# Alternating the two column halves in the v projection and the attention sums of the last stage

## The chip, the cores and the metric

The kernel runs on one core of a Trainium2 chip. The metric is device time in microseconds (us) of that core, the median of several runs of the same program. TensorE multiplies (PE; its weight loads are listed as PEld), VectorE (DVE), ScalarE (ACT) and GpSimd (POOL) do the element-wise work, SyncE (SP) issues the DMAs.

## The reference, cut to what matters

A small vision tower over 64 images of 196 tokens with width 192: patches are embedded, then a linear-attention block, a ternary feed-forward block, a softmax attention block across the images, and a quantized feed-forward block follow, each with a residual. The change lies in the third of these blocks' attention, where the sequence is the 64 images and the batch the 196 tokens:

```
T, B, E = x.shape                      # 64 images, 196 tokens, 192
q = (x @ Wq.T + bq) * SCALING
k = x @ Wk.T + bk
v = x @ Wv.T + bv                      # 12 heads of 16
scores = jnp.einsum('bqd,bkd->bqk', q, k)
probs = softmax(scores)
attn = jnp.einsum('bqk,bkd->bqd', probs, v)
return attn.transpose(1, 0, 2).reshape(T, B, E) @ Wout.T + bout
```

## The kernel before

The program has three stages, one after the other: phase_a (embedding and linear attention), phase_b (ternary feed-forward) and phase_c (softmax attention and quantized feed-forward in one fused loop). Only phase_c is touched. It works on 98 tiles of 128 rows; a tile holds two tokens (b = 0, 1) of 64 images each. Two tiles make a couple, and 49 couples pass through a software pipeline: one turn of `body` handles, for i = 0 (the first tile) and i = 1 (the second tile), the steps of several tiles and couples at different depths (s0 to s4 are tiles, d[3] and d[4] couples of the feed-forward part). Each engine runs the same `body` in its own fixed order, and semaphores tie the engines together; the loop's back edge comes after every two couples.

In TensorE's order a tile has these steps, by lines of the profile: scores (1933), transposes of the attention result (1942), q (1904), output projection (1953), k (1904), transposes of y, the normalised input (1966), transposes of the probabilities (1977), v (1896) and the attention sums (2035). The second tile carries the feed-forward part as well: the down projection (1993) and the transposes of its input xq (2004) stand ahead of v, and the up projection (1912) stands around the attention sums, two thirds ahead of them and one third behind.

For v, `project_v` is called twice, o = 0 and o = 1. The out partitions 64 * o to 64 * o + 64 are one half of the array's columns; the half o = 0 gets its four matmuls first (two tokens b, two pieces k of the contraction), then o = 1 its four. For the attention sums the half is the token b: six matmuls (pairs of heads) for b = 0, then six for b = 1. The operands are 32-bit floats, and the trace holds two records for each such matmul.

On the other engines, VectorE adds the bias to k (2287), clips the hidden layer g (2231), adds the bias to v (2315, after v), takes the reciprocal and divides the attention sums (2323 and 2326, after the sums), and normalises y (2262). GpSimd adds a bias (2166), scales and rounds the clipped hidden layer (2171, 2172) and takes the inverse root for y (2142, 2143), in this order. ScalarE copies y (2080), the probabilities (2087) and xq (2094) out of PSUM and runs the gelu (2102).

Of the kernel before, what the change touches and what calls it, by code (L numbers as in the profile page):

```python
# [33 lines left out]
KT = 2  # L34
# [24 lines left out]
def reuse(eng, done, n, bufs=2):  # L59

    if isinstance(n, int) and n <= bufs:
        return
    eng.wait_ge(done, n - bufs)
# [1644 lines left out]
def phase_c(nc, t, src, dst, bank, sem, arrived, stored, weights):  # L1708
# [3 lines left out]
    with ExitStack() as ctx:  # L1712
        def sb(name, shape, dt=F32):
            return ctx.enter_context(nc.sbuf_tensor("c_" + name, shape, dt))

        def s(name):
            return sem("c_" + name)

        S = IMAGES
        B = 2  # L1720
        PAIRS = H // 2
        N2 = 256
        W = weights
        ident, w_q, w_k, w_v, w_out, b_qk, b_v, b_out = W.ident, W.w_q, W.w_k, W.w_v, W.w_out, W.b_qk, W.b_v, W.b_out
# [10 lines left out]
        y_t = sb("y_t", [KP, 2, KT, 128])  # L1735
# [31 lines left out]
        o = sb("o", [128, 2, D])  # L1767
# [11 lines left out]
        v_p = bank[3][:, 0:D]  # L1779
# [16 lines left out]
        v_done = s("v_done")  # L1796
# [47 lines left out]
        def tiles(couples, i):  # L1844

            def tile(at):
                c = couples[-(at // 2)]
                return (2 * c[0] - 1 + at % 2, at % 2) if c else None

            return [tile(i - k) for k in range(5)]  # L1850

        def v_buffer(couples, i, stage):

            return 2 * couples[-((i - stage) // 2)][1] + (i - stage) % 2
# [32 lines left out]
        def _(pe):  # L1887
# [1 line left out]
            pe.wait_ge(prepped, 1)  # L1889
            pe.wait_ge(v_preset, 2)  # L1890

            def project_v(n, p, o):

                for b in range(B):
                    for k in range(KT):
                        last = pe.matmul(v_p[64 * o:64 * o + 64, b * 96:(b + 1) * 96],  # L1896
                                         y_t[:, p, k, 64 * b:64 * b + 64], w_v[:, k, o, :],
                                         start=(k == 0), stop=(k == KT - 1))
                return last

            def project_qk(n, p, w, to, done):
                for g_ in range(HG):
# [13 lines left out]
            def body(*d):  # L1916
                for i in range(2):
                    s0, s1, s2, s3, s4 = tiles(d, i)
                    if s2:
                        n, p = s2  # L1920
# [3 lines left out]
                        for j in range(4):  # L1924
# [5 lines left out]
                            for g_ in range(HG):  # L1930
                                for b in range(B):
                                    cols_ = slice(64 * b, 64 * b + 64)
                                    last = pe.matmul(bank[4 + j][cols_, g_ * S:(g_ + 1) * S], q_t[rws, p, g_, cols_],  # L1933
                                                     k_t[rws, p, g_, cols_], start=True, stop=True)
                            last.then_inc(s_done, 1)
                    if s4:
                        n, p = s4
# [3 lines left out]
                        for k in range(KT):  # L1941
                            last = pe.transpose(at_p[:, k, :], a[:, k * KP:(k + 1) * KP], ident[:])  # L1942
# [6 lines left out]
                    if s4:  # L1949
                        n, p = s4  # L1950
                        pe.wait_ge(at_copied, n)
                        for k in range(KT):
                            last = pe.matmul(out_p, a_t[:, k, :], w_out[:, k, :], start=(k == 0), stop=(k == KT - 1))  # L1953
# [5 lines left out]
                    if s0:  # L1959
                        n, p = s0  # L1960
# [4 lines left out]
                        for k in range(KT):  # L1965
                            last = pe.transpose(yt_p[:, k, :], y[:, k * KP:(k + 1) * KP], ident[:])  # L1966
                        last.then_inc(yt_done, 1)
                    if s3:

                        n, p = s3  # L1970
# [3 lines left out]
                        for half in range(2):  # L1974
                            for j in range(3):
                                pair = half * 3 + j
                                last = pe.transpose(pt_p[half][:, j * 128:(j + 1) * 128],  # L1977
                                                    probs[:, p, 2 * pair:2 * pair + 2, :].rearrange("p a b -> p (a b)"),
                                                    ident[:])
                            last.then_inc(pt_done, 1)  # L1980
                    if i == 1 and d[4]:

                        n, p = d[4]
# [7 lines left out]
                        for c in range(2):  # L1991
                            for j in range(HJ):
                                last = pe.matmul(down_p[:, c, :], hq[:, p, j, c * 128:(c + 1) * 128], q2[:, j, :],  # L1993
                                                 start=(j == 0), stop=(j == HJ - 1))
                        last.then_inc(down_done, 1)
                    if i == 1 and d[3]:

                        n, p = d[3]
# [3 lines left out]
                        for c in range(2):  # L2002
                            for k in range(KT):
                                last = pe.transpose(xt_p[:, k, c * 128:(c + 1) * 128], xq[:, c, k * KP:(k + 1) * KP],  # L2004
                                                    ident_h[:])
                        last.then_inc(xt_done, 1)
                    if s1:

                        reuse(pe, v_ready, s1[0], 1)
                        reuse(pe, mid_ready, s1[0], 3)  # L2010
                        project_v(*s1, 0)
                        project_v(*s1, 1).then_inc(v_done, 1)
                    if i == 1 and d[3]:

                        n, p = d[3]
# [11 lines left out]
                    if s3:  # L2027
                        n, p = s3
                        pe.wait_ge(pt_copied, n * 2)
                        reuse(pe, a_ready, n, 1)  # L2030
                        if s0:
                            pe.wait_ge(yt_copied, s0[0])
                        for b in range(B):
                            for pair in range(PAIRS):
                                last = pe.matmul(o_p[64 * b:64 * b + 64, pair * 34:(pair + 1) * 34],  # L2035
                                                 p_t[:, pair, 64 * b:64 * b + 64],
                                                 v[:, v_buffer(d, i, 3), b, pair].rearrange("p a b -> p (a b)"),
                                                 start=(pair == 0), stop=(pair == PAIRS - 1), skip_group_check=True)
                        last.then_inc(pv_done, 1)
                    if i == 1 and d[3]:  # L2040
                        if s1:
                            pe.wait_ge(k_ready, s1[0])
                        up(2)

            pipeline(pe, COUPLES, 6, body)

        @block.scalar
# [368 lines left out]
```

## Time and profile before

| | us |
|---|---|
| median of 3 runs | 3093.62 |
| lowest and highest run | 3087.57 to 3100.16 |
| the profiled execution | 3090.89 |
| its span | 3089.1 |

In the span TensorE is busy for 2889.6 us (94%), VectorE for 2388.3 (77%), GpSimd for 1698.4 (55%) and ScalarE for 1440.6 (47%). The third stage takes the last third of the span, from about 2100 us on. A row of the timeline merges neighbouring records of one line; its length runs from the first start to the last end, so the last start is the end less the length of one record (0.25 us on line 1896, 0.22 on line 2035).

### The profile page before, as it was taken

What the parts mean: (1) busy time and instruction counts of PE and PEld (TensorE: products, weight loads), DVE (VectorE), ACT (ScalarE), POOL (GpSimd) and SP (SyncE); (2) the same over time, 40 slices, a digit from 0 to 9 for tenths busy, and PEclk for the clock granted to TensorE, in tenths of its full rate; (3) what the DMA queues carried; (4) which work ended last, traced back from release to release, by engine and by line L of the source; (5) the groups of instructions that cost most, each with busy time, mean ns of one, the idle gap of its engine ahead of it and who ended that gap; (6) DMA issues with size and microseconds to landing.
All of it is one profiled execution on the core that took longest, in us unless ns stands there. A gap on an engine that the chain in (4) does not pass through costs nothing. (4 is left out here: it accounts for less than half of the span.)

```text
span 3089.1 us, 82819 instructions
## 1 busy us (share of the span) xinstructions
PE 2889.6 (94%) x28414; PEld 2535.0 (82%) x28414; DVE 2388.3 (77%) x6844; ACT 1440.6 (47%) x3595; POOL 1698.4 (55%) x3513
## 2 busy tenths in 40 slices
PE   5899999999999999999869999996999999999996
PEld 4788888888888888888758888886899999999995
DVE  5888888888888877777746666666688888888885
ACT  2434343434343434343423333331566666666664
POOL 4656565656565656565536666663444444444444
PEclk7999999999999999999979999997899999999997
DMA  3111111111111111111032222210011111111110
GB/s 99 37 41 40 38 41 37 45 34 47 32 47 31 47 32 47 31 47 31 14 79 62 61 61 61 61 54 21 24 34 31 33 31 31 33 33 31 33 31 21
DMA packets 254846, 126.75 MB, mean 41 GB/s; under 512 B 139604, under 2 KB 253012, under 8 KB 254676
## 3 DMA queue, kind: packets, MB, share of 16 engines
q1 hardware_dynamic: 254772, 125.80, 16.0%
q8 instruction: 42, 0.69, 0.1%
q14 instruction: 32, 0.26, 0.0%
HBM read 90.26 MB, written 29.04 MB: 39 GB/s over the span
## 5 line engine op out<-in xcount | busy, mean ns | idle before, releaser
L500 PE MATMUL bank<-a_xf_t,a_w_gu 96*128 96x256 f32 x1568 | 374.0, 382 | 0.7 <-ACT a_xf_t L785 0.7
L500 PEld LDWEIGHTS bank<-a_xf_t,a_w_gu 96*128 96x128 f32 x1568 | 288.5, 191 | 45.3 <-ACT a_xf_t L785 0.9
L1483 ACT ACTIVATE b_gelu<-bank,b_b,b_scale 128x256 f32<-128x256 f32 x294 | 139.5, 570 | 291.8 <-PE bank L1423 291.8
L1448 PE MATMUL bank<-b_w_centred,b_gelu 128*128 128x193 f32 x1176 | 208.0, 333 | 27.4 <-DVE b_h_new L1646 14.9
L1448 PEld LDWEIGHTS bank<-b_w_centred,b_gelu 128*128 128x128 f32 x1176 | 194.3, 192 | 38.0 <-ACT b_gelu L1483 19.7
L558 PE MATMUL bank<-a_w_tok,a_pixels 128*128 128x192 f32 x1176 | 204.6, 331 | 11.8 <-DMA a_pixels<-pixels 9.0
L1010 DVE TENSOR_TENSOR a_scores<-bank,a_mask 128x384 f32<-128x384 f32 x392 | 189.5, 545 | 24.3 <-PE bank L512 24.3
L558 PEld LDWEIGHTS bank<-a_w_tok,a_pixels 128*128 128x128 f32 x1176 | 193.5, 193 | 16.9 <-issue 16.8
L705 ACT ACTIVATE a_up_tanh<-bank 128x256 f32<-128x256 f32 x196 | 75.5, 385 | 261.6 <-PE bank L500 261.6
L721 ACT ACTIVATE a_qk_sq<-bank 128x384 f32<-128x384 f32 x98 | 48.1, 491 | 240.3 <-PE bank L520 240.3
L1904 PE MATMUL bank<-c_y_t,c_w_q 96*128 96x128 f32 x1176 | 151.5, 280 | 0.5 <-ACT c_y_t L2080 0.5
L849 POOL TENSOR_TENSOR a_qk_c<-a_qk_n,a_rows_in 128x192 f32<-128x192 f32 x196 | 117.5, 629 | 62.6 <-DVE a_qk_n L1174 62.6
L512 PEld LDWEIGHTS bank<-a_qk_t 16*128 16x128 f32 x2352 | 109.2, 188 | 48.8 <-issue 26.1
L512 PE MATMUL bank<-a_qk_t 16*128 16x128 f32 x2352 | 144.3, 297 | 5.2 <-ACT a_qk_t L792 4.4
L1904 PE MATMUL bank<-c_y_t,c_w_k 96*128 96x128 f32 x1176 | 149.0, 277 | 0.0
L2102 ACT ACTIVATE c_g<-bank,c_cols 128x256 f32<-128x256 f32 x294 | 144.2, 563 | 9.1 <-PE bank L1912 3.5
L1092 DVE TENSOR_TENSOR a_h<-bank,a_b_tok 128x384 f32<-128x384 f32 x49 | 27.3, 557 | 154.9 <-PE bank L558 154.9
L1904 PEld LDWEIGHTS bank<-c_y_t,c_w_k 96*128 96x128 f32 x1176 | 145.9, 194 | 0.0
L2183 POOL TENSOR_TENSOR c_h_new<-c_o,c_f_hb 128x384 f32<-128x384 f32 x49 | 48.7, 994 | 175.1 <-DVE c_o L2308 175.1
L1904 PEld LDWEIGHTS bank<-c_y_t,c_w_q 96*128 96x128 f32 x1176 | 142.8, 196 | 1.1 <-ACT c_y_t L2080 1.0
L1420 PE MATMUL bank<-b_y_t,b_w 128*128 128x256 f32 x588 | 140.7, 389 | 1.1 <-ACT b_y_t L1493 1.1
L2035 PE MATMUL bank<-c_v,c_p_t 128*64 128x34 f32 x2352 | 138.9, 229 | 0.6 <-ACT c_p_t L2087 0.6
(329 smaller groups left out, 8256.5 us busy)
## 6 DMA issues: line engine op xcount, KB each, us to landing
residual<-a_h_new SPq DMA_DIRECT2D x49, 192.0 KB, 2.1
b_h_in<-residual SPq DMA_DIRECT2D x49, 192.0 KB, 2.5
b_h_res<-residual SPq DMA_DIRECT2D x49, 192.0 KB, 2.5
residual<-b_h_new SPq DMA_DIRECT2D x49, 192.0 KB, 2.0
c_h_in<-residual SPq DMA_DIRECT2D x196, 48.0 KB, 2.1
c_h_res<-residual SPq DMA_DIRECT2D x196, 48.0 KB, 2.1
out<-c_h_new SPq DMA_DIRECT2D x196, 48.0 KB, 1.9
a_pixels<-pixels SPq DMA_DIRECT2D x14, 588.0 KB, 4.5
```

Of the source, the lines that this page charges most:

```text
L500: last = pe.matmul(gu_p[j % 2][:, part * N2:(part + 1) * N2], w_gu[:, k, part, j * 128:(j + 1) * 128], xf_t[:, k, :], start=(k == 0), stop ...
L512: last = pe.matmul(bank[4 + j][:, g * FC:(g + 1) * FC], qk_t[r, p, c, 1, g, :], qk_t[r, p, c, 0, g, :], start=True, stop=True)
L558: last = pe.matmul(tok_p[:, c, :], pixels[:, p, k, c * FC:(c + 1) * FC], w_tok[:, k, :], start=(k == 0), stop=(k == PIX_T - 1))
L705: nc.scalar.activation(up_tanh[:, j, :], gu_p[j % 2][:, 0:N2], ACT.Tanh, scale=0.5)\
L849: last = tt(qk_c[:, c, hs, :], qk_n[:, c, hs, :], rows_in[:, p, c, part * DH:(part + 1) * DH].unsqueeze(1) .broadcast_to([FC, H, DH]), ALU ...
L1010: tt(scores[:, c, j * HG:(j + 1) * HG, :], bank[4 + j][:, 0:HG * FC].rearrange("p (g n) -> p g n", g=HG), mask[:, p, c, :].unsqueeze(1).br ...
L1420: pe.matmul(up_p[j], w1[:, 0, j * 128:(j + 1) * 128], y_t[:, p, 0, :], start=True, stop=False)
L1448: last = pe.matmul(down_p[:, c, :], gelu[:, p, j, c * 128:(c + 1) * 128], w2_c[:, j, :], start=(j == 0), stop=(j == HJ - 1))
L1483: nc.scalar.activation(gelu[:, p, j, :], up_p[j], ACT.Gelu_apprx_tanh, bias=b1[:, j:j + 1], scale=scale[:, 0:1]).then_inc(gelu_ready, 1)
L1904: last = pe.matmul(to[:, g_ * 128:(g_ + 1) * 128], w[:, k, g_, :], y_t[:, p, k, :], start=(k == 0), stop=(k == KT - 1))
L2035: last = pe.matmul(o_p[64 * b:64 * b + 64, pair * 34:(pair + 1) * 34], p_t[:, pair, 64 * b:64 * b + 64], v[:, v_buffer(d, i, 3), b, pair]. ...
L2102: nc.scalar.activation(g[:, p, j, :], up_p[j // 2][:, j % 2 * N2:(j % 2 + 1) * N2], ACT.Gelu, bias=cols[:, 1, j:j + 1], scale=cols[:, 0, j ...
```

## The change

`project_v` takes both halves in one call, and its innermost loop is now over the half o; the semaphore is raised by the last matmul, as before. In the attention sums the loops over the token b and the pair of heads change places, so that b is innermost. The matmuls, their operands, the accumulation within each half and the waits stay as they are.

```diff
@@ -1889,14 +1889,15 @@
             pe.wait_ge(prepped, 1)
             pe.wait_ge(v_preset, 2)
 
-            def project_v(n, p, o):
+            def project_v(n, p):
 
                 for b in range(B):
                     for k in range(KT):
-                        last = pe.matmul(v_p[64 * o:64 * o + 64, b * 96:(b + 1) * 96],
-                                         y_t[:, p, k, 64 * b:64 * b + 64], w_v[:, k, o, :],
-                                         start=(k == 0), stop=(k == KT - 1))
-                return last
+                        for o in range(2):
+                            last = pe.matmul(v_p[64 * o:64 * o + 64, b * 96:(b + 1) * 96],
+                                             y_t[:, p, k, 64 * b:64 * b + 64], w_v[:, k, o, :],
+                                             start=(k == 0), stop=(k == KT - 1))
+                last.then_inc(v_done, 1)
 
             def project_qk(n, p, w, to, done):
                 for g_ in range(HG):
@@ -2008,8 +2009,7 @@
 
                         reuse(pe, v_ready, s1[0], 1)
                         reuse(pe, mid_ready, s1[0], 3)
-                        project_v(*s1, 0)
-                        project_v(*s1, 1).then_inc(v_done, 1)
+                        project_v(*s1)
                     if i == 1 and d[3]:
 
                         n, p = d[3]
@@ -2030,8 +2030,8 @@
                         reuse(pe, a_ready, n, 1)
                         if s0:
                             pe.wait_ge(yt_copied, s0[0])
-                        for b in range(B):
-                            for pair in range(PAIRS):
+                        for pair in range(PAIRS):
+                            for b in range(B):
                                 last = pe.matmul(o_p[64 * b:64 * b + 64, pair * 34:(pair + 1) * 34],
                                                  p_t[:, pair, 64 * b:64 * b + 64],
                                                  v[:, v_buffer(d, i, 3), b, pair].rearrange("p a b -> p (a b)"),
```

TensorE's order around the second tile's steps, before (the names are out<-in by the program's tiles; c_w_v and c_y_t give v, c_v and c_p_t the attention sums, c_xq_t and c_q the up projection):

```order
L1993 MATMUL bank<-c_q,c_hq 128x192 x12
L1999 REGISTER_ALU
L2004 MATMUL bank<-c_ident_h,c_xq 96x128 x4
L1896 MATMUL bank<-c_w_v,c_y_t 64x96 x8
L1912 MATMUL bank<-c_xq_t,c_q 128x256 x8
L2029 REGISTER_ALU
L2035 MATMUL bank<-c_v,c_p_t 64x34 x12
L1912 MATMUL bank<-c_xq_t,c_q 128x256 x4
```

and the same place now:

```order
L1994 MATMUL bank<-c_q,c_hq 128x192 x12
L2000 REGISTER_ALU
L2005 MATMUL bank<-c_ident_h,c_xq 96x128 x4
L1897 MATMUL bank<-c_w_v,c_y_t 64x96 x8
L1913 MATMUL bank<-c_xq_t,c_q 128x256 x8
L2029 REGISTER_ALU
L2035 MATMUL bank<-c_v,c_p_t 64x34 x12
L1913 MATMUL bank<-c_xq_t,c_q 128x256 x4
```

Between the groups nothing moves, and only line numbers shift by one; the eight matmuls of v and the twelve of the attention sums change places inside their own group, which these rows fold into one.

TensorE's order around the first tile's steps, where v and the attention sums stand next to each other, before:

```order
L1966 MATMUL bank<-c_ident,c_y 96x128 x2
L1977 MATMUL bank<-c_ident,c_probs 128x128 x6
L63 REGISTER_ALU
L1896 MATMUL bank<-c_w_v,c_y_t 64x96 x8
L2029 REGISTER_ALU
L2035 MATMUL bank<-c_v,c_p_t 64x34 x12
L1933 MATMUL bank<-c_k_t,c_q_t 64x64 x24
```

and now:

```order
L1967 MATMUL bank<-c_ident,c_y 96x128 x2
L1978 MATMUL bank<-c_ident,c_probs 128x128 x6
L63 REGISTER_ALU
L1897 MATMUL bank<-c_w_v,c_y_t 64x96 x8
L2029 REGISTER_ALU
L2035 MATMUL bank<-c_v,c_p_t 64x34 x12
L1934 MATMUL bank<-c_k_t,c_q_t 64x64 x24
```

Here too the groups keep their places, and the halves alternate inside the two groups of 64 columns. The other engines' orders are unchanged.

## Rows read from the trace of the kernel before

**Rows 1.** Windows view, steady third stage: length, each engine's busy us (records), then shares.
```profile
core 0: us, PE busy (x) PEld busy (x) DVE busy (x) ACT busy (x) POOL busy (x), PEclk, DMA share, GB/s
...
2400.00:2600.00 200.00, 200.00 (x3030) 187.89 (x3028) 163.38 (x530) 132.84 (x281) 95.64 (x153) 1.00 0.13 32
```

**Rows 2.** Groups by line: names, shapes, xcount | busy us, mean ns | idle before us.
```profile
L2035 PE MATMUL bank<-c_v,c_p_t 128*64 128x34 f32 x2352 | 138.9, 229 | 0.6 <-ACT c_p_t L2087 0.6
...
L1896 PE MATMUL bank<-c_w_v,c_y_t 96*64 96x96 f32 x1568 | 126.3, 256 | 0.0
...
L533 PE MATMUL bank<-a_qk_t,a_state 128*128 128x128 f32 x588 | 78.7, 284 | 0.0
...
L527 PE MATMUL bank<-a_scores,a_v_f 128*32 128x128 f32 x2352 | 75.8, 278 | 0.0
```

**Rows 3.** Timeline, first tile: start us, us, engine, line, xcount [idle before].
```profile
2609.71 1.01 PE L1896 MATMUL bank<-c_w_v,c_y_t 96*64 96x96 f32 x13
...
2610.56 0.25 PE L1896 MATMUL bank<-c_w_v,c_y_t 96*64 96x96 f32 x1
...
2610.56 0.28 PE L2035 MATMUL bank<-c_v,c_p_t 128*64 128x34 f32 x2
...
2610.64 0.25 PE L1896 MATMUL bank<-c_w_v,c_y_t 96*64 96x96 f32 x1
...
2610.68 0.22 PE L2035 MATMUL bank<-c_v,c_p_t 128*64 128x34 f32 x1
...
2610.72 0.25 PE L1896 MATMUL bank<-c_w_v,c_y_t 96*64 96x96 f32 x1
...
2610.74 1.13 PE L2035 MATMUL bank<-c_v,c_p_t 128*64 128x34 f32 x20
```

**Rows 4.** Timeline, second tile; the first row is from a window ending at 2618.97.
```profile
2618.59 0.54 PE L1896 MATMUL bank<-c_w_v,c_y_t 96*64 96x96 f32 x4
...
2618.59 1.26 PE L1896 MATMUL bank<-c_w_v,c_y_t 96*64 96x96 f32 x16
...
2618.78 0.58 ACT L2094 COPY c_xq_t<-bank 96x512 bf16<-96x512 bf16 x1 [0.75 <-PE bank L2004]
...
2619.78 1.05 PE L1912 MATMUL bank<-c_xq_t,c_q 96*128 96x256 bf16 x8
...
2620.76 1.38 PE L2035 MATMUL bank<-c_v,c_p_t 128*64 128x34 f32 x24
```

**Rows 5.** Timeline of one couple, from the first tile's k to the second's y.
```profile
2607.40 1.50 PE L1904 MATMUL bank<-c_y_t,c_w_k 96*128 96x128 f32 x12
...
2608.94 0.87 DVE L2287 TENSOR_SCALAR c_k_t<-bank,c_b_qk 128x128 f32<-128x128 f32 x3 [0.98 <-PE bank L1904]
...
2609.73 1.26 DVE L2231 TENSOR_SCALAR c_g<-c_g,c_levels 128x768 f32<-128x768 f32 x2
...
2611.07 0.59 POOL L2166 TENSOR_TENSOR c_f_hb<-c_h_mid,c_b 128x192 f32<-128x192 f32 x1 [3.56 <-DVE c_g L2231]
...
2613.27 1.47 POOL L2172 TENSOR_SCALAR c_hq<-c_g 128x1536 bf16<-128x1536 f32 x1
...
2615.55 0.64 DVE L2262 TENSOR_SCALAR c_y<-c_h_in,c_mv,c_r 128x192 f32<-128x192 f32 x1 [0.28 <-POOL c_r L2143]
...
2616.32 0.21 PEld L1966 LDWEIGHTS bank<-c_ident,c_y 128*96 128x96 f32 x2
...
2616.41 0.38 PE L1966 MATMUL bank<-c_ident,c_y 128*96 128x128 f32 x2
```

**Rows 6.** Timeline of the next couple, the same two points.
```profile
2625.89 1.50 PE L1904 MATMUL bank<-c_y_t,c_w_k 96*128 96x128 f32 x12
...
2634.20 0.64 DVE L2262 TENSOR_SCALAR c_y<-c_h_in,c_mv,c_r 128x192 f32<-128x192 f32 x1 [0.43 <-POOL c_r L2143]
...
2634.97 0.42 PE L1966 MATMUL bank<-c_ident,c_y 128*96 128x128 f32 x2
```

**Rows 7.** Waits, 2200 to 3020: us in total, times, longest.
```profile
DVE c_y L2262 <- POOL c_r L2143: 20.1, 44, 4.4
```

## The prediction

> **What bounds the kernel now.** I read the windows view of the third stage first. In a steady stretch of 200 us TensorE is busy for all 200, its weight loads for 188, at a granted clock of 1.00, while VectorE is busy for 163 [rows 1]. That looks like a stage that TensorE alone sets. The reader should not stop at that. The next view is the timeline of two couples (a couple is two tiles of 128 rows, one turn of the loop body), followed from one fixed point, the end of the first tile's k projection (line 1904). In the first couple it ends at 2607.40 + 1.50 = 2608.90. From there work goes two ways, and both meet at the transposes of y of the second tile (line 1966). One way is TensorE's own queue. The other is VectorE and GpSimd: k (line 2287) at 2608.94 with an idle gap of 0.98 ended by PE, the clip (line 2231), then GpSimd, which had idled 3.56 us for that clip and now has five operations (lines 2166, 2171, 2172, 2142, 2143) before it releases VectorE's y (line 2262, gap 0.28 ended by POOL), which ends at 2615.55 + 0.64 = 2616.19 [rows 5]. The first weight load of line 1966 starts at 2616.32, 0.13 behind y. In the next couple y ends at 2634.84 and the matmul of line 1966 starts at 2634.97, again 0.13 behind [rows 6]. The GpSimd wait on line 2262 comes 44 times [rows 7]. So the second tile's transposes start when y is there, and TensorE has been brought to just that point: the two ways tie.
>
> From that point the loop closes on TensorE: transposes end at 2616.79, the next k ends at 2625.89 + 1.50 = 2627.39, so 10.60 us [rows 5, 6]. Period of the first couple: 2616.79 - 2608.90 = 7.89, plus 10.60 = 18.49. Of the second: 2635.39 - 2627.39 = 8.00, plus 10.60 = 18.60. Mean 18.55. The place of a saving now decides its worth: inside the 10.60 it counts in full, inside the 7.89 only until the other way ends last.
>
> **The change part by part.** No instruction is added or removed and no wait is new; 16 records per tile on line 1896 and 24 on line 2035 (1568 and 2352 over 98 tiles [rows 2], two records for each matmul) are put in another order. No DMA and no other engine's queue is touched.
>
> *Do column parts run at once?* Twice the trace says yes. Line 527 alternates four column quarters with all 128 rows and is busy 75.8 us for 2352 records; line 533, the same moving shape on the whole width, is busy 78.7 us for 588 [rows 2]: four at once, each as fast as one. And where line 1896 runs out into line 2035 in the first tile, records of 1896 on one half start at 2610.56, 2610.64, 2610.72, while 2035 on the other half starts one at 2610.56, another before 2610.68, then 2610.68 and 2610.74 [rows 3]. Each half keeps its own pace beside the other, 0.08 a record on line 1896 and 0.06 on line 2035.
>
> The Trainium skill, "TensorE: Matmul & The Clock Gate", Part 3 ("What overlaps and what doesn't"), says that a weight load runs beside matmuls in flight only where its row group is another one. Here both halves use the same rows, so by that rule alternation would buy nothing and even take away overlap; rows 2 and 3 speak against it, and what it would give is the slower rival below.
>
> *Second tile, line 1896.* First to last start now: 1.26 - 0.25 = 1.01 [rows 4]. Four records of the first half take 0.54 - 0.25 = 0.29, three steps of 0.08 and 0.05 for a slow first one; sixteen in turn would take 15 x 0.08 + 0.05 = 1.25, so the second half is already pulled ahead in part. Both halves abreast, the time is that of eight: 0.29 + 4 x 0.08 = 0.61. Saved 0.40. *Second tile, line 2035*: now 1.38 - 0.22 = 1.16; after, eleven steps of 0.06 = 0.66. Saved 0.50. Both lie inside the 10.60. One cover is thin: line 1912 behind 1896 needs ScalarE's copy of line 2094, which ends at 2618.78 + 0.58 = 2619.36; now 1912 starts at 2619.78, after at 2619.38 [rows 4]. With the lag of 0.13 that line 1966 shows, 0.11 would be lost. Bounds 0.79 and 0.90 a couple; I take the middle, 0.85.
>
> *First tile.* Lines 1896 and 2035 stand behind each other, and their seam overlaps already: from 2609.71 to the last start, 2610.74 + 1.13 - 0.22 = 2611.65, it is 1.94 [rows 3]. After: 0.61 + 0.08 + 0.66 = 1.35, saved 0.59. This lies inside the 7.89, on the way that ties with the other. Everything on the other way (k, clip, GpSimd, y) starts from the end of k and none of it waits for line 1896 or 2035. So TensorE arrives 0.59 early and stands idle for y. I cost this part at 0; its lower end is nothing, its upper end 0.59, if the tie had slack. I take 0 because the second couple shows the transposes waiting already: its 8.00 is longer than the 7.89 although TensorE's work is the same.
>
> *Sum.* 44 regular couples [rows 7] x 0.85 = 37.4. The other 5 of 49 fill and drain the pipeline; between 0 and 0.85 + 0.59 each, I take 0.5, so 2.5. Together 40 us. The profiled execution took 3090.9 (span 3089.1), which gives 3051; the median of the runs lies 2.7 above it, well inside their spread of 12.6. Forecast 3051, 1.3% faster. The new period should be 18.55 - 0.85 = 17.7.
>
> **The rivals.**
> *TensorE alone sets the stage.* If the 0.13 behind y is no wait, both savings count: 0.90 + 0.59 = 1.49 x 44 = 66, and 4 for the rest: 3021. For it: busy 100%. Against it: the equal 0.13 in both couples, and the longer second couple. Between this and the forecast lies a chain with a little slack, 3030 to 3045.
> *A new wait eats half.* With 0.85 gone, some copy of ScalarE or VectorE's attention division could end last instead; 0.4 to 0.6 a couple remain, so 3064 to 3073. For it: VectorE is busy 163 of 200 us [rows 1] and would be at 163/200 x 18.55/17.7 = 85%. Against it: its idle time stands behind PE.
> *Halves take turns (slower).* If a load for one half has to wait for the other half's matmul, every record costs its own step: line 1896 1.25 against 1.01, line 2035 23 x 0.06 = 1.38 against 1.16, so 0.46 in the second tile; in the first 1.25 + 0.08 + 1.38 = 2.71 against 1.94, 0.77, which the tie then passes on. 1.23 x 44 = 54, with the rest 59: 3150. It decides from the first pair: if the second half's first record starts a whole step (0.08) or more behind. This is the skill's rule taken at its word. Rows 2 and 3 are strongly against it.
> *Nothing happens.* The engine pulls the second half ahead anyway, and its reach might be spent the same way in the new order: 3091. Against it: only part of 1896's halves overlap now (1.01 where 0.61 is possible).
>
> **How the numbers follow.** Forecast (3045 to 3058) 0.66; a chain with some slack 0.10; TensorE alone 0.08; a new wait 0.08; nothing 0.04; turns 0.04. The range leaves out the last two, TensorE alone, and the upper end of the new wait: 3030 to 3068. About 0.5%, 15 us, is what a measurement of this kernel can tell from no change. Faster by more than that: 0.66 + 0.10 + 0.08 + 0.08 = 0.92; within it 0.04; slower 0.04.
>
> **What would show it.** Line 1896 in the second tile should take about 0.61 from first to last start, line 2035 about 0.66, with both halves' first records within 0.01 of each other. The period should be near 17.7; TensorE should show idle time of about half a microsecond a couple ahead of line 1966, ended by VectorE's y. If the period is near 17.1 and that gap is missing, the tie was none and the first tile's saving counted. If line 1912 idles behind line 2094, the thin cover was too thin. If the two lines last as long as before, pulling ahead already did the work; if they last 1.25 and 1.38, the halves take turns.

## The result, and the profile after

The changed kernel takes 3050.43 us in the median of four runs (3045.49 to 3051.56) against 3092.03 for the kernel before (four runs). The ratio is 0.9859, with a 95% interval from 0.9836 to 0.9883: 1.4% faster, or 41.6 us. The profiled execution took 3051.56, its span 3049.8. Lines of phase_c from `project_v` to the attention sums stand one number higher than before (1897 for v, 1905 for q and k, 1913 for the up projection, 1934 for the scores, 1967 for the transposes of y); the attention sums stay on 2035.

The windows view of the stretch of [rows 1], of the changed kernel (length, busy us and records of each engine, granted clock, DMA share, GB/s):

```profile
core 0: us, PE busy (x) PEld busy (x) DVE busy (x) ACT busy (x) POOL busy (x), PEclk, DMA share, GB/s
...
2400.00:2600.00 200.00, 196.09 (x3140) 180.41 (x3139) 169.82 (x556) 139.03 (x295) 99.17 (x159) 1.00 0.13 33
```

TensorE is now idle for 4 us in these 200 although the time is shorter, VectorE is busy 170 us instead of 163, and the granted clock is still 1.00.

The timeline of the second tile answers to [rows 4]. First a window that ends just behind the first two records of v, then the rows of the whole tile (start us, us, engine, line, count, idle time before it):

```profile
2616.38 0.30 PE L1897 MATMUL bank<-c_w_v,c_y_t 96*64 96x96 f32 x2
```

```profile
2616.38 0.88 PE L1897 MATMUL bank<-c_w_v,c_y_t 96*64 96x96 f32 x16
...
2616.57 0.58 ACT L2094 COPY c_xq_t<-bank 96x512 bf16<-96x512 bf16 x1 [0.74 <-PE bank L2005]
...
2617.20 1.05 PE L1913 MATMUL bank<-c_xq_t,c_q 96*128 96x256 bf16 x8
...
2618.18 0.89 PE L2035 MATMUL bank<-c_v,c_p_t 128*64 128x34 f32 x24
```

The first two records of v last 0.30 us together, no longer than the first record of one half alone (0.25, and 0.05 for the slow first one). Their starts lie 0.007 us apart in the trace, where two records of the same half start 0.08 apart. So they belong to the two halves, and the halves start together. From the first to the last start, v takes 0.88 - 0.25 = 0.63 (1.01 before) and the attention sums 0.89 - 0.22 = 0.67 (1.16 before). ScalarE's copy of xq ends at 2616.57 + 0.58 = 2617.15, and the up projection starts at 2617.20.

The same couple from the first tile's k to the second tile's y answers to [rows 5]; the last row is the next couple's first k, which answers to the k of [rows 6]:

```profile
2605.07 1.50 PE L1905 MATMUL bank<-c_y_t,c_w_k 96*128 96x128 f32 x12
...
2606.61 0.87 DVE L2287 TENSOR_SCALAR c_k_t<-bank,c_b_qk 128x128 f32<-128x128 f32 x3 [0.89 <-PE bank L1905]
...
2607.38 0.88 PE L1897 MATMUL bank<-c_w_v,c_y_t 96*64 96x96 f32 x16
...
2608.09 0.89 PE L2035 MATMUL bank<-c_v,c_p_t 128*64 128x34 f32 x24
...
2608.89 0.59 POOL L2166 TENSOR_TENSOR c_f_hb<-c_h_mid,c_b 128x192 f32<-128x192 f32 x1 [3.37 <-DVE c_g L2231]
...
2611.10 1.47 POOL L2172 TENSOR_SCALAR c_hq<-c_g 128x1536 bf16<-128x1536 f32 x1
...
2612.26 1.50 PE L1905 MATMUL bank<-c_y_t,c_w_k 96*128 96x128 f32 x12
...
2613.39 0.64 DVE L2262 TENSOR_SCALAR c_y<-c_h_in,c_mv,c_r 128x192 f32<-128x192 f32 x1 [0.70 <-POOL c_r L2143]
...
2614.16 0.17 PEld L1967 LDWEIGHTS bank<-c_ident,c_y 128*96 128x96 f32 x2 [0.59 <-issue]
...
2614.16 0.42 PE L1967 MATMUL bank<-c_ident,c_y 128*96 128x128 f32 x2 [0.41 <-DVE c_y L2262]
...
2622.82 1.50 PE L1905 MATMUL bank<-c_y_t,c_w_k 96*128 96x128 f32 x12
```

k ends at 2606.57 and VectorE takes it up at 2606.61. TensorE does v and the sums of the first tile in 1.38 us up to the last start (2608.09 + 0.89 - 0.22 = 2608.76; 1.94 before) and has ended the second tile's k at 2613.76. Then it stands still for 0.41 us, with y (line 2262) ending at 2614.03 and the first weight load 0.13 behind it at 2614.16. From k to the end of the transposes of y it is 2614.58 - 2606.57 = 8.01; from there to the next k, 2624.32 - 2614.58 = 9.74, where it was 10.60. The chain of waits is the work that ended last, followed back from each step to what released it. Between 2600 and 2640 it never left TensorE in the kernel before; now it runs over the other way (start us, us, engine and line):

```profile
2607.48 1.19 DVE c_g L2231 x2
...
2608.91 0.57 POOL c_f_hb L2166
...
2609.48 1.53 POOL c_g L2171
...
2611.10 1.47 POOL c_hq L2172
...
2612.57 0.16 POOL c_r L2142
...
2612.81 0.56 POOL c_r L2143
...
2613.39 0.65 DVE c_y L2262
...
2614.16 0.42 PE bank L1967 x2
```

The waits view from 2200 to 2980 (us in total, times, longest) has the waits that this brought forward; the first answers to [rows 7]:

```profile
DVE c_y L2262 <- POOL c_r L2143: 31.3, 44, 4.7
...
PEld bank L1967 <- issue: 21.0, 41, 0.6
...
PE bank L1967 <- DVE c_y L2262: 18.0, 44, 4.3
```

VectorE waits 31.3 us for GpSimd's r, where it was 20.1, and TensorE waits for y 44 times, which that view did not list as a repeated wait before. Without the longest, which belongs to the fill, that is (18.0 - 4.3) / 43 = 0.32 us a couple on the matmuls, and 21.0 / 41 = 0.51 on the weight loads ahead of them. Measured from the first transposes of xq of one couple to those of the next, over the 38 couples in the middle, the period is 18.55 us in the trace of before and 17.67 in this one (17.59 and 17.75 by turns).

### The profile page after: what moved, and what is told of

It reads as the page before. It is cut to its first block and busy times, and to the rows that moved or that the text cites. A ratio compares the mean times of both kernels' runs of the same rounds, so it can differ in the third digit from the quotient of the medians.

```text
span 3049.8 us, 82819 instructions
## 1 busy us (share of the span) xinstructions
PE 2831.6 (93%) x28414; PEld 2467.1 (81%) x28414; DVE 2385.6 (78%) x6844; ACT 1435.4 (47%) x3595; POOL 1701.5 (56%) x3513
## 5 line engine op out<-in xcount | busy, mean ns | idle before, releaser
L1010 DVE TENSOR_TENSOR a_scores<-bank,a_mask 128x384 f32<-128x384 f32 x392 | 189.5, 545 | 24.4 <-PE bank L512 24.4
L652 PE MATMUL bank<-a_w_down,a_gated 128*128 128x192 f32 x784 | 135.8, 327 | 1.5 <-DVE a_gated L1003 1.4
```

Source lines behind the costliest of these rows:

```text
L652: last = pe.matmul(down_p[:, c, :], gated[:, j, c * FC:(c + 1) * FC], w_down[:, j, :], start=(j == 0), stop=(j == GJ - 1))
L1010: tt(scores[:, c, j * HG:(j + 1) * HG, :], bank[4 + j][:, 0:HG * FC].rearrange("p (g n) -> p g n", g=HG), mask[:, p, c, :].unsqueeze(1).br ...
```

## The experiments

Two theories are held against each other. **The loop theory**: from the end of the first tile's k two ways run side by side to the second tile's transposes of y, TensorE's own work and the chain over VectorE and GpSimd. They tie in the kernel before. Only the second tile's v and sums lie on the part that both share, so only their saving counts. **The additive theory**: TensorE is the bound, and each record saved counts where it is. Periods are measured as above, in the trace of each run. Runs e1 to e4 share one set of runs of the kernel before, e5 to e8 another, e9 and e10 a third, so the ratio to the kernel before is what is compared between these sets.

### One tile at a time: e1 and e2

In both kernels `project_v` and the loop of the attention sums got a condition that chooses the order; in e1 it holds for i == 1, in e2 for i == 0:

```diff
-                        project_v(*s1)
+                        project_v(*s1, i == 1)
...
-                        for pair in range(PAIRS):
-                            for b in range(B):
+                        steps = [(b, pair) for pair in range(PAIRS) for b in range(B)]
+                        if not (i == 1):
+                            steps = [(b, pair) for b in range(B) for pair in range(PAIRS)]
+                        for b, pair in steps:
```

> The halves alternate in the second tile alone; in the first tile v and the attention sums keep the old order. Theory (the saving counts only on the part of the loop that both ways share, and the first tile's saving ends in an idle wait for y): the time of the full change, about 3050 (3046 to 3055), and no idle time of TensorE ahead of the second tile's transposes of y beyond the 0.1 us of before. Rival (each saved record counts where it is): the second tile holds about 0.87 of the 1.45 us saved by TensorE, so about 60% of the 42 us gained, 3067.

Measured: 3059.64 us, ratio 0.9890 (0.9874 to 0.9907), period 17.69. The timeline of e1 at the second tile's y (2265 is y there, 1968 its transposes):

```profile
2600.93 0.64 DVE L2265 TENSOR_SCALAR c_y<-c_h_in,c_mv,c_r 128x192 f32<-128x192 f32 x1 [0.29 <-POOL c_r L2146]
...
2601.70 0.21 PEld L1968 LDWEIGHTS bank<-c_ident,c_y 128*96 128x96 f32 x2
...
2601.78 0.38 PE L1968 MATMUL bank<-c_ident,c_y 128*96 128x128 f32 x2
```

> The halves alternate in the first tile alone. Theory: almost nothing, 3085 to 3092, though TensorE's own work is 0.59 us a couple shorter; the time appears as idle time ahead of the second tile's transposes of y. Rival (each saved record counts where it is): 40% of the 42 us, about 3075.

Measured: 3094.74 us, ratio 1.0002 (0.9993 to 1.0012), period 18.53. The waits view of e2, from 2220 to 2980:

```profile
PEld bank L1968 <- issue: 20.0, 39, 0.6
...
PE bank L1968 <- DVE c_y L2265: 13.1, 41, 0.4
```

In the loop the two runs divide the gain cleanly: the second tile takes 0.86 us off the period, the first 0.02. In e2 TensorE's saved time turns up as waits for y, 41 of them. The median of e2 lies 2.7 us above the expected 3085 to 3092, in a set whose kernel before stands at 3092.90; by the ratio nothing changed, as the theory had it. In e1 the first weight load again starts 0.13 behind the end of y, and no idle time is printed. That is the loop theory, and the additive one is out: 40% of the gain should have come from the first tile. Yet e1 lies nearly 10 us above its expected 3050, outside the expected range, while its period is within 0.02 of the changed kernel's. Those microseconds are not in the loop; e9 and e10 look for them.

### One piece at a time: e3 and e4

The same condition, constant: in e3 true for v and false for the sums, in e4 the other way round.

```diff
-                        project_v(*s1)
+                        project_v(*s1, True)
...
+                        if not (False):
+                            steps = [(b, pair) for b in range(B) for pair in range(PAIRS)]
```

> The halves alternate in v of both tiles, the attention sums keep the old order. Theory: only the second tile's v counts, 1.01 to 0.64 us from first to last start, less what the copy of xq holds back: 0.35 x 44 = 15, so 3075 (3072 to 3079). Rival (v works only together with the sums, or both tiles count): 3091, or 0.37 plus the first tile's share of about 0.2, 3066.

Measured: 3077.44 us, ratio 0.9945 (0.9926 to 0.9963), period 18.16.

> The halves alternate in the attention sums of both tiles, v keeps the old order. Theory: the second tile's sums count, 1.16 to 0.67 us, 0.49 x 44 = 22, so 3069 (3065 to 3073); with v alone and sums alone adding up to the whole change. Rival (both tiles count): 0.49 plus about 0.4 in the first tile, x 44 = 39, 3052.

Measured: 3074.82 us, ratio 0.9937 (0.9921 to 0.9954), period 18.05.

v takes 0.39 off the period and the sums 0.50; together 0.89, against 0.88 for both at once. These are the savings of the second tile alone, 0.38 and 0.49 by the rows above, so the two pieces add up and neither needs the other. In time e3 gained 15.5 us, as expected (15), and e4 18.1 where 22 was expected, a miss by its range, though its period has the whole 0.50.

### Taking the other way shorter: e5 to e8

GpSimd works on the hidden layer in two steps (2171 and 2172) ahead of r for the second tile. In e5, e6 and e7 the second of them was moved behind r:

```diff
                        tt(r[:, p:p + 1], r[:, p:p + 1], power[:, 0:1], ALU.pow).then_inc(r_ready, 1)
+                    if i == 1 and d[4]:
+                        n, p = d[4]
+                        q_steps.wait(pool)
+                        ts(hq[:, p], g[:, p], 1.0, -ROUND, ALU.mult, ALU.add).then_inc(hq_ready, 1)
...
-                        q_steps.link(pool, ts(g[:, p], g[:, p], means[:, 3:4], ROUND, ALU.mult, ALU.add))
-                        ts(hq[:, p], g[:, p], 1.0, -ROUND, ALU.mult, ALU.add).then_inc(hq_ready, 1)
+                        q_steps.mark(ts(g[:, p], g[:, p], means[:, 3:4], ROUND, ALU.mult, ALU.add))
```

e5 is the changed kernel with this edit, e6 the kernel before with it, e7 the second tile alone (as e1) with it, and e8 the changed kernel without it.

> The changed kernel, with GpSimd's rounding of the hidden layer (line 2172) moved behind the inverse root for the second tile's y (lines 2142 and 2143), so that y no longer waits for it. Theory (TensorE idles for the chain from k over the clip and GpSimd to y): in the two couples read from the changed kernel's trace the transposes of y end 0.60 and 0.45 us later than TensorE's own work allows; that idle time goes and the first tile's saving counts, 0.52 x 44 = 23, so 3027 (3022 to 3035), with a period near 17.15. Rival (the idle time has another cause): 3050.

Measured: 3030.19 us, ratio 0.9797 (0.9780 to 0.9813), period 17.15. The timeline around the second tile's y in e5 (line 2148 is the moved step, 2266 y), and the windows view of the stretch shown above:

```profile
2616.45 1.47 POOL L2148 TENSOR_SCALAR c_hq<-c_g 128x1536 bf16<-128x1536 f32 x1
...
2617.45 0.58 DVE L2266 TENSOR_SCALAR c_y<-c_h_in,c_mv,c_r 128x192 f32<-128x192 f32 x1
...
2618.33 0.24 PEld L1967 LDWEIGHTS bank<-c_ident,c_y 128*96 128x96 f32 x2
...
2618.44 0.38 PE L1967 MATMUL bank<-c_ident,c_y 128*96 128x128 f32 x2
```

```profile
core 0: us, PE busy (x) PEld busy (x) DVE busy (x) ACT busy (x) POOL busy (x), PEclk, DMA share, GB/s
...
2400.00:2600.00 200.00, 199.99 (x3291) 186.09 (x3288) 176.90 (x572) 142.77 (x305) 102.78 (x166) 1.00 0.14 34
```

> The kernel before, with the same move of GpSimd's rounding and nothing else. Theory (in the kernel before both ways tie, so TensorE's own work takes over at once): only the 0.11 us by which every second couple was longer, 0.055 x 44 = 2, so 3088 (3083 to 3092). Rival (the chain to y alone was the limit and TensorE had slack): about the same gain as in the changed kernel, 3068.

Measured: 3091.45 us, ratio 0.9988 (0.9978 to 0.9997), period 18.49.

> Alternating halves in the second tile alone, with the same move of GpSimd's rounding. Theory: the first tile's TensorE work is as long as before, so it sets the loop again and the move gains no more than the 2 us that it gains in the kernel before: 3048 (3043 to 3053). The distance from here to the run with both tiles is then the worth of the first tile's saving, 0.5 x 44 = 22. Rival (the move of GpSimd's work is itself the gain): 3027.

Measured: 3058.05 us, ratio 0.9881 (0.9864 to 0.9897), period 17.63. In its timeline the weight load is well behind y:

```profile
2615.50 0.49 DVE L2269 TENSOR_SCALAR c_y<-c_h_in,c_mv,c_r 128x192 f32<-128x192 f32 x1
...
2616.60 0.24 PEld L1968 LDWEIGHTS bank<-c_ident,c_y 128*96 128x96 f32 x2
```

> The changed kernel itself, beside the three runs with GpSimd's work moved, as their common reference on the same chip. All theories: 3050 (3045 to 3055).

Measured: 3054.25 us, ratio 0.9867 (0.9851 to 0.9884), period 17.67.

The same edit on GpSimd is worth 0.06 us a couple in the kernel before (18.55 to 18.49: every couple then takes what only every second one took), 0.06 with the second tile alone (17.69 to 17.63) and 0.52 in the changed kernel (17.67 to 17.15). In e7 the weight load at 2616.60 comes 0.61 behind the end of y (2615.99), so TensorE's own work sets the time there; in e5 0.30 behind (2618.33 against 2618.03), and TensorE is busy for all 200 us again. In the couples on either side of that one the distance in e5 is about 0.13 (2601.06 to 2601.19, 2635.34 to 2635.48), with no idle time and the same period: the two ways lie close together here too, and a distance of 0.13 alone does not show that time is lost. The first tile's saving, worth nothing before, is 0.48 us a couple once y is no longer late (17.63 to 17.15). That shows both halves of the theory: the tie, and what holds the first tile's saving back. In time e7 missed its range (3043 to 3053) by 5 us, as e1 did, and the distance from e7 to e5 is 27.9 us where 22 was expected; 0.48 x 44 = 21 of it is the loop's. e5 is also the best version here: 24 us below the changed kernel of the same set, 65 below the kernel before.

### The microseconds outside the loop: e9 and e10

Both alternate in the second tile always. The first tile alternates in e9 only in the couples written out around the repeated loop, where a couple's number is a Python integer, and in e10 only inside the loop.

```diff
-                        project_v(*s1)
+                        project_v(*s1, i == 1 or isinstance(s1[0], int))
...
+                        if not (i == 1 or isinstance(n, int)):
```

> The halves alternate in every second tile, and in the first tile only outside the repeated loop, that is in the couples that fill and drain the pipeline. The run with the second tile alone had a period of 17.69 us against 17.67 with both tiles, yet was 5 us longer in its profiled span; its couple after the first feed-forward transposes took 29.8 us against 24.6, at a mean granted clock of 0.67 against 0.85. Theory (the first tile's alternation is worth something in the fill alone, where it shortens that one couple): 3051 (3047 to 3056), with that couple near 24.6 us. Rival (the 5 us belong to the loop): 3058, with that couple near 29.8 us.

Measured: 3050.14 us, ratio 0.9860 (0.9840 to 0.9881), period 17.69; one couple of the fill, from the first transposes of xq to the second, 24.7 us.

> The halves alternate in every second tile, and in the first tile only inside the repeated loop; the couples that fill and drain keep the old order in the first tile. Theory (the loop gains nothing from the first tile): the time of the second tile alone, 3057 (3053 to 3062), with the long couple of 29.8 us in the fill. Rival: 3051.

Measured: 3057.83 us, ratio 0.9886 (0.9865 to 0.9907), period 17.67; that couple 28.2 us in the profiled execution, which took 3051.3 and was the quickest of the four (the others 3057.8 to 3058.1).

By the medians the first tile's alternation is worth 7 to 8 us outside the loop and next to nothing inside it (e10 at 0.9886, e1 at 0.9890). The windows view over that one couple shows where a part of them lies: of the kernel before, the changed kernel, e1, e9 and e10 in this order (columns as in the first row).

```profile
core 0: us, PE busy (x) PEld busy (x) DVE busy (x) ACT busy (x) POOL busy (x), PEclk, DMA share, GB/s
...
2180.20:2210.00 29.80, 26.01 (x280) 23.50 (x281) 16.26 (x54) 13.07 (x27) 11.88 (x14) 0.73 0.07 17
```

```profile
2184.00:2208.60 24.60, 20.32 (x283) 18.46 (x281) 16.02 (x55) 12.88 (x28) 11.99 (x14) 0.85 0.08 20
```

```profile
2183.20:2213.00 29.80, 26.03 (x282) 23.51 (x281) 16.09 (x55) 13.22 (x28) 11.86 (x14) 0.67 0.07 17
```

```profile
2182.80:2207.50 24.70, 20.45 (x282) 18.55 (x281) 16.10 (x55) 12.88 (x28) 11.98 (x14) 0.85 0.08 20
```

```profile
2179.20:2207.40 28.20, 24.43 (x281) 22.00 (x282) 15.67 (x53) 12.91 (x27) 11.87 (x14) 0.74 0.07 16
```

VectorE is busy for 16 us in all five. What differs is TensorE: 20.3 and 20.5 us busy at a granted clock of 0.85 where the couple is short, 24.4 to 26.0 at 0.67 to 0.74 where it is long. The clock stands at one of two levels, 1.2 and 2.4 GHz, and these figures are means over both. The kernel before spends the first 13.4 us of the couple at the lower level with TensorE busy all the while; the changed kernel is at the higher level from 1.6 us into the couple, for 16.9 us:

```profile
2180.20:2193.60 13.40, 13.40 (x121) 11.52 (x122) 6.14 (x23) 7.57 (x15) 2.36 (x6) 0.50 0.08 19
```

```profile
2185.60:2202.50 16.90, 15.03 (x248) 13.49 (x244) 10.60 (x35) 10.45 (x22) 9.27 (x10) 1.00 0.05 14
```

Why the low stretch is longer in one order than in the other was not tried. TensorE has waits for y of 3.8 to 4.3 us in this part in all five.

This couple accounts for 3.5 us between e9 and e10. The profiled execution of e10 was as quick as that of e9 all the same, because it came to the couple 3.6 us earlier (2179.2 against 2182.8), half of that before the first v of the third stage (2121.5 against 2123.3), where the two kernels are the same. Of the three slower executions of e10 there is no trace, so where the rest of the 7 to 8 us lies is not shown.

## Why the prediction was right, and where a step was off

- **The loop and its tie** held. The prediction read the tie from 0.13 between y and the weight load in both couples; e2 (1.0002), e5 and e7 show it from three sides, and e6 gives back just the 0.06 that the longer second couple had cost on average. The forecast period was 17.7, the measured one 17.67. The gap ahead of the transposes of y is there: 0.41 us in the couple shown, 0.32 on average on the matmuls and 0.51 on their weight loads, where about half a microsecond was forecast.
- **Both halves abreast** held. 0.61 and 0.66 from first to last start were worked out, 0.63 and 0.67 measured. The Trainium skill, "TensorE: Matmul & The Clock Gate", Part 3 ("What overlaps and what doesn't"), would let a weight load run beside matmuls only in another row group. The measurement decides against it for column halves: the two first records last 0.30 us together, and 16 records take 0.63 where turns would have taken 1.25.
- **The thin cover** was taken for thinner than it is. The prediction took 0.85 between 0.79 and 0.90 because the up projection might start 0.13 behind ScalarE's copy. It starts 0.05 behind (2617.15 to 2617.20), and the last record of v starts at 2617.01, 0.19 ahead of it. That step was 0.18 before (2619.60 to 2619.78), so little or nothing is lost: the period fell by 0.88. Over 44 couples that is 38.7 us where 37.4 was forecast.
- **The first tile at nothing** held for the loop (0.02 us a couple in e2) but not for the kernel. The step that failed is the term for the five couples that fill and drain: it took 0.5 us each, at worst nothing, as a share of TensorE's savings. The remainder, 41.6 - 38.7 = 3 us, agrees with the 2.5 forecast by luck, in its size and not in its cause. In e1 the loop's share is 0.86 x 44 = 37.8, yet the run gained 33.3, so 4.5 were lost outside the loop, below the lower end of the term, though the interval of that ratio (29 to 39 us gained) just takes in 37.8. The comparison of e9 and e10 is clearer: 7.7 us between two kernels whose periods differ by 0.02. In the traces one couple of the fill took 29.8 us before and 24.6 after, 5.2 less, at a mean granted clock of 0.85 instead of 0.73, which the prediction did not price. Why the clock rose earlier, and where the rest lies, stays open.
- **The rivals.** TensorE alone (3021) is out, by e2 and by the wait for y; it is nearly what e5 makes of it, 3030. Nothing and turns are out by the records themselves. The new wait that eats half did not come.

## What to carry to other kernels

An engine that is busy for all of a stretch can still be waiting at one point of it: look for a fixed distance between a releaser's end and the start it releases, in several turns of the loop. It is a reason to test and no proof, as e5 has the same distance at no cost; the test is to make the other way shorter, as e5 to e7 do. Where two ways tie, ask of each saving whether it lies on the part that both share; of the 1.43 us of TensorE's time that this change saved in a couple, 0.56 lay in the first tile, beside the other way, and 0.48 of it came back only when GpSimd's order was changed as well. Small matmuls on the two column halves of the array ran abreast here when they were issued by turns (v in 0.63 us instead of 1.01, the attention sums in 0.67 instead of 1.16), for the cost of another loop order.

## What was not expected of the hardware

A single couple of the fill took 24.6 us or 29.8 depending on the order of a few matmuls in the first tile (the changed kernel and e1), at mean granted clocks of 0.85 and 0.67, with the same work on every engine. Ahead of it TensorE had stood idle for y for 2.8 us in both. Here several microseconds changed hands in the fill without a cause in the steady loop, so the comparison by the period of the loop was the steadier one. And a weight load that needs ScalarE's copy started 0.05 us behind it, while the one that waits for VectorE's y starts 0.13 behind: the prediction lent the 0.13 to the other place, and it did not hold there.
